# Loads moved behind the first Toeplitz tiles of a fused convolution, adapter and attention kernel

### What is the reference?

```python
x = x + s4d(x, log_dt, C, log_A_real, A_imag, D, length)   # long convolution, masked by length
x = x + lora(x, adapter_ids, base_weight, base_bias, A_w, B_w)
x = x + attention(x, Wq, Wk, Wv, Wo, q_norm_w, k_norm_w, k_cache, v_cache, block_table, cache_seqlens)
x = x + mix(x, weights, condition)

def s4d(u, ...):                       # u [64, 32, 512]
    K = 2.0 * einsum('hn,hnl->hl', Ct, exp(dtA[:, :, None] * arange(512))).real
    y = irfft(rfft(u, 1024) * rfft(K, 1024)[None])[..., :512] + u * D[:, None]
    return y * (arange(512)[None, :] < length[:, None])[:, None, :]

def lora(x, ids, W, bias, A, B):
    return einsum('bsd,od->bso', x, W) + bias + einsum('bsr,bor->bso', einsum('bsd,brd->bsr', x, A[ids]), B[ids])
```

### What was edited?

The loads of `own` (the mask of the adapters), `bias` and `x` are issued after the first four Toeplitz tiles, and that of `norm_w` after the first projection weights. Tile 3 is read from DRAM with 64 partitions, so that it needs no `spread_half`. Tile 2 is spread by VectorE and no longer by ScalarE. VectorE does `spread_half` of tile 0 ahead of the store of the second round of kernels, and those of tiles 4 and 5 ahead of the two halves of `leave_x2(0)`. The products of zeros ahead of convolution 0 are three and no longer four; the two of 512 columns ahead of convolution 2 are gone, and three of 128 columns stand ahead of convolution 1.

```diff
--- before.py
+++ after.py
@@ -55,8 +55,10 @@
 KC_PIECES = NW - W_RING
 NEW_AT = 2
 NH = HK // GH
-DVE_SPREADS = 3,
-SPIN = 7, 6, 4, 2
+DVE_SPREADS = 2, 3
+WHOLE = 3,
+SPIN = 7, 6, 3
+SHORT_SPIN = 3
 EARLY = 3
 LATE = 7
 PSIZE, NPP, PAGES = 32, 16, 64
@@ -221,8 +223,10 @@
     parts_ready = sem("parts_ready")
     rope_angle, rope_trig = sem("rope_angle"), sem("rope_trig")
 
+    rows_in_dram = lambda g: HP if g in WHOLE else QP
+    halves_until = lambda g: sum(n not in WHOLE for n in range(g + 1))
     toep_src = [bass.AP(tensor=io["kpad"], offset=CG * g * (PADK + L) + 1,
-                        ap=[[1, QP], [PADK + L, CG], [1, L + P - QP]]) for g in range(NG)]
+                        ap=[[1, rows_in_dram(g)], [PADK + L, CG], [1, L + P - rows_in_dram(g)]]) for g in range(NG)]
 
     seq_src = bass.AP(tensor=io["ints"].tensor, offset=INT_AT["seq_len"].start, ap=[[1, B], [0, HS], [1, 1]])
     bias_src = bass.AP(tensor=io["bias"].tensor, offset=0, ap=[[1, P], [P, LC], [1, 1]])
@@ -241,7 +245,8 @@
             eng.wait_ge(k_stored[g // (NG // 2)][g // 2 % 2], 32)
         if g == TILES:
             eng.wait_ge(conv_done, 3)
-        eng.dma_start(toep[g][0:QP], toep_src[g]).then_inc(toep_in[g], 16)
+        n = rows_in_dram(g)
+        eng.dma_start(toep[g][0:n, :, 0:L + P - n], toep_src[g]).then_inc(toep_in[g], 16)
 
     def sync(sp):
         sp.dma_start(ssm, io["ssm"].rearrange("p (a b) -> p a b", a=5)).then_inc(ssm_in, 16)
@@ -254,20 +259,20 @@
         sp.wait_ge(zeros_set, 1)
         sp.dma_start(io["kpad"][:, 0:PADK], zeros[0:S, :]).then_inc(pad_stored, 16)
         sp.dma_start(wb, io["wb_t"].rearrange("(c p) o -> p c o", p=P)).then_inc(lora_in, 16)
-        sp.dma_start(own, io["own"].rearrange("p (b s) -> p b s", b=B)).then_inc(own_in, 16)
-        sp.dma_start(bias, bias_src, allow_slow_non_contiguous=True).then_inc(bias_in, 16)
-        sp.dma_start(norm_w, io["norm_w"].unsqueeze(0).broadcast_to([P, 2, D])).then_inc(norm_in, 16)
         store_kernels(sp, 0, 0)
-        sp.dma_start(x1, io["x"].rearrange("p (g l) -> p g l", g=NG)).then_inc(x_in, 16)
         sp.wait_ge(pad_stored, 16)
         for g in range(NG // 2):
             load_toep(sp, g)
+        sp.dma_start(x1, io["x"].rearrange("p (g l) -> p g l", g=NG)).then_inc(x_in, 16)
+        sp.dma_start(own, io["own"].rearrange("p (b s) -> p b s", b=B)).then_inc(own_in, 16)
+        sp.dma_start(bias, bias_src, allow_slow_non_contiguous=True).then_inc(bias_in, 16)
         store_kernels(sp, 1, 0)
 
         def load_w(n):
             sp.dma_start(m.wqkv[:, n * LC * L:(n + 1) * LC * L], io["wqkv"][W_ORDER[n]]).then_inc(m.w_in[n], 16)
 
         load_w(0)
+        sp.dma_start(norm_w, io["norm_w"].unsqueeze(0).broadcast_to([P, 2, D])).then_inc(norm_in, 16)
         for g in range(NG // 2, TILES - 1):
             load_toep(sp, g)
         load_w(1)
@@ -372,7 +377,10 @@
 
     def spread_kernels(eng, copy, g):
 
-        eng.wait_ge(lower_half, g + 1)
+        if g in WHOLE:
+            eng.wait_ge(toep_in[g], 16)
+        else:
+            eng.wait_ge(lower_half, halves_until(g))
         copy(toep[g][HP:P, :, 0:L], toep[g][0:HP, :, HP:L + HP]).then_inc(spread[by_dve(g)], 1)
 
     def rows_of(part):
@@ -411,7 +419,7 @@
         store_kernels(act, 1, 1)
         act.wait_ge(at_turned, 1)
         act.activation(a_t.rearrange("p c n -> p (c n)"), p_at[:], ACT.Copy).then_inc(at_ready, 1)
-        for g in range(3):
+        for g in range(2):
             spread_kernels(act, copy, g)
         leave_x1t(act, copy, 0)
         leave_x1t(act, copy, 1)
@@ -501,8 +509,8 @@
         leave_kernels(0)
         angles(1)
         weights(1)
+        spread_half(dve, 0)
         leave_kernels(1)
-        spread_half(dve, 0)
 
         def finish_x1(part):
 
@@ -518,27 +526,28 @@
             tt(hm[:, k].rearrange("p (b q) -> p b q", b=B), p_h[k].rearrange("p (b q) -> p b q", b=B),
                own[:, :, 0:HS], ALU.mult).then_inc(h_masked, 1)
 
-        def leave_x2(k):
+        def leave_x2(k, i):
 
             n = LC // 2
-            for i in range(2):
-                dve.wait_ge(z_done, 2 * k + i + 1)
-                tt(m.x2t[:, k, n * i:n * (i + 1)], bank[i][:, 0:n * P].rearrange("p (c n) -> p c n", c=n),
-                   wide(bias[:, n * i:n * (i + 1)], [P, n, P], 2), ALU.add).then_inc(m.x2t_ready, 1)
-
-        for g in range(1, 4):
-            spread_half(dve, g)
+            dve.wait_ge(z_done, 2 * k + i + 1)
+            tt(m.x2t[:, k, n * i:n * (i + 1)], bank[i][:, 0:n * P].rearrange("p (c n) -> p c n", c=n),
+               wide(bias[:, n * i:n * (i + 1)], [P, n, P], 2), ALU.add).then_inc(m.x2t_ready, 1)
+
+        spread_half(dve, 1)
+        spread_half(dve, 2)
+        spread_kernels(dve, dve.tensor_copy, 2)
         spread_kernels(dve, dve.tensor_copy, 3)
         dve.wait_ge(keep_ready, 1)
         dve.wait_ge(x_in, 16)
         finish_x1(0)
         finish_x1(1)
-        spread_half(dve, 4)
         dve.wait_ge(own_in, 16)
         mask_h(0)
         dve.wait_ge(bias_in, 16)
-        leave_x2(0)
-        for g in range(5, NG):
+        for i in range(2):
+            spread_half(dve, 4 + i)
+            leave_x2(0, i)
+        for g in range(6, NG):
             spread_half(dve, g)
 
         def second_half(step):
@@ -548,15 +557,16 @@
                 leave_x1t(dve, dve.tensor_copy, 2)
             elif step == 3:
                 mask_h(1)
-                leave_x2(1)
+                for i in range(2):
+                    leave_x2(1, i)
 
         return second_half
 
     def tensor(pe):
-        def keep_busy(n):
+        def keep_busy(n, blocks=LC):
 
             for _ in range(n):
-                pe.matmul(bank[7][:], zeros, wide(zeros, [P, LC, P], 1), start=True, stop=True)
+                pe.matmul(bank[7][:, 0:blocks * P], zeros, wide(zeros, [P, blocks, P], 1), start=True, stop=True)
 
         pe.wait_ge(zeros_set, 1)
         for f in range(2):
@@ -620,8 +630,8 @@
         pe.wait_ge(xr_ready, 2)
         keep_busy(SPIN[2])
         convolve(0)
+        keep_busy(SHORT_SPIN, 1)
         convolve(1)
-        keep_busy(SPIN[3])
         convolve(2)
         convolve(3)
         turn_x1(0)
```

### Where does the old version spend its time?

How to read it: one execution, slowest core, us unless ns; L and a number is a source line. 1 busy time by engine, 2 the same in 40 slices (tenths; PEclk the granted TensorE clock), 3 DMA queues, 4 the chain that set the end, 5 groups by cost and what they waited for, 6 DMA issues and landing times.

```text
span 379.9 us, 6250 instructions; the slowest of 8 cores (374.4 to 379.9 us)
## 1 busy us (share of the span) xinstructions
PE 367.3 (97%) x2110; PEld 246.5 (65%) x2110; DVE 197.7 (52%) x572; ACT 193.0 (51%) x548; POOL 156.0 (41%) x270
## 2 busy tenths in 40 slices
PE   8869999999999999999999999999999999999995
PEld 3435756644454453777777777787877877777773
DVE  5855556345445435677766667676766661002001
ACT  5142474388878853555656666655666661000000
POOL 6685844275765350866270726455370000000000
PEclk9896999999999999999999999999999999999999
DMA  7788907699999033054224070604149790000000
GB/s 131 228 198 242 307 6 204 199 286 301 290 332 369 13 103 121 8 216 120 103 56 168 3 221 2 221 3 167 55 131 339 211 393 36 0 0 28 2 0 28
DMA packets 21785, 55.45 MB, mean 146 GB/s; under 512 B 3225, under 2 KB 12250, under 8 KB 19194
## 3 DMA queue, kind: packets, MB, share of 16 engines
q1 hardware_dynamic: 15690, 35.57, 30.2%
q0 software_dynamic: 5600, 19.43, 15.1%
q10 hardware_dynamic: 464, 0.06, 0.1%
HBM read 54.45 MB, written 0.61 MB: 145 GB/s over the span
## 4 chain that ended last, share of the span: by engine, by line
PE 59%; DVE 1%; issue 0%; ACT 0%
PE bank L917 15%; PE bank L931 15%; PE bank L893 14%; PE bank L902 7%; PE bank L919 4%; PE bank L903 2%; PE bank L873 1%; PE bank L939 1%; PE bank L881 0%; ACT sm_t L1014 0%; DVE sm_t L1091 0%; DVE x L1118 0%; DVE new_v L1071 0%; DVE sm_t L1103 0%; DVE rope L1079 0%
## 5 line engine op out<-in xcount | busy, mean ns | idle before, releaser
L847 PE MATMUL bank<-wqkv,keys 128*128 128x512 f32 x160 | 72.2, 594 | 0.0
L1014 ACT ACTIVATE sm_t<-sm_t,nm_t 128x544 f32<-128x544 f32 x64 | 47.8, 748 | 40.3 <-DVE nm_t L1096 40.0
L917 PE MATMUL bank<-pt_t,wqkv 128*128 128x128 f32 x512 | 67.7, 275 | 0.0
L780 POOL COPY keys<-wqkv 128x256 f32 x112 | 43.1, 434 | 56.5 <-issue 56.5
L893 PE MATMUL bank<-keys,q 128*128 128x512 f32 x128 | 66.2, 600 | 0.0
L1022 ACT ACTIVATE pt_t<-bank 128x512 f32<-128x512 f32 x64 | 37.7, 589 | 50.8 <-PE bank L903 50.6
L917 PEld LDWEIGHTS bank<-pt_t,wqkv 128*128 128x128 f32 x512 | 62.2, 192 | 0.8
L931 PE MATMUL bank<-wqkv,q 128*128 128x512 f32 x128 | 55.6, 595 | 0.0
L902 PEld LDWEIGHTS bank<-ident,sm_t 128*128 128x128 f32 x256 | 31.8, 141 | 34.2 <-issue 31.4
L931 PEld LDWEIGHTS bank<-wqkv,q 128*128 128x128 f32 x128 | 39.3, 308 | 15.8 <-DVE q L1109 0.8
L1091 DVE CUSTOM_DVE_ANT_0 sm_t<-bank,rope,fmax_t 128x512 f32<-128x512 f32 x64 | 47.6, 744 | 0.1
(11 more groups left out here) (155 smaller groups left out, 477.0 us busy)
## 6 DMA issues: line engine op xcount, KB each, us to landing
wqkv<-in_wqkv SPq DMA_DIRECT2D x12, 1024.0 KB, 11.9
wqkv<-in_k_pages SPq DMA_DIRECT2D x8, 1024.0 KB, 14.7
wqkv<-in_wo SPq DMA_DIRECT2D x8, 1024.0 KB, 12.5
q<-kpad SPq DMA_DIRECT2D x4, 304.0 KB, 6.4
wqkv<-kpad SPq DMA_DIRECT2D x4, 304.0 KB, 7.9
wqkv<-in_wb_t SPq DMA_DIRECT2D x1, 1024.0 KB, 8.3
keys<-in_xr SPq DMA_DIRECT2D x1, 512.0 KB, 6.3
new_k<-in_x SPq DMA_DIRECT2D x1, 512.0 KB, 4.7
```

The source lines that it names most:

```text
L780: last = pool.tensor_copy(stage[:, b % K_RING, i:i + 1], cache[:, bass.ds(page, 1)])
L847: last = pe.matmul(pJ[u % len(pJ)].rearrange("p g d -> p (g d)"), x[:, c], weights[:, n % W_RING, c], start=(c == 0), stop=(c == LC - 1))
L917: pe.matmul(out, vg[:, b % 2, c, D * g:D * (g + 1)], pt[:, j, P * c:P * (c + 1)], start=(c == 0), stop=False)
L1014: act.activation(sm[:, i % 3], sm[:, i % 3], ACT.Exp, bias=nm[:, i % 3:i % 3 + 1], scale=SCALE, accum_out=den[:, i % 4:i % 4 + 1]).then_in ...
```

### How long did it take before?

| | us |
|---|---|
| median of 3 runs | 381.55 (378.55 to 381.79) |
| profiled execution, its own time | 382.05 |
| its span, slowest core (core 4) | 379.9 |
| spans of the 8 cores | 374.4 to 379.9 |
| TensorE busy | 367.3 (97%) |
| VectorE busy | 197.7 (52%) |
| ScalarE busy | 193.0 (51%) |
| GpSimd busy | 156.0 (41%) |

### Did it help?

The edit saved 0.75% of the run time.

The kernel after took 378.88 us (median of 20 runs, 376.5 at the lowest) against 381.88 us for the kernel before in the same sessions: a ratio of 0.9925, with a 95% interval of 0.9907 to 0.9942, or 2.2 to 3.6 us less. Ratios here leave disturbed executions out, and so are not always the quotient of the medians beside them. The profiled execution took 378.14 us, with a span of 376.0 us on its slowest core (core 0; the cores lie between 371.7 and 376.0 us).

A forecast was written before the change was run, and what follows sets the result against it. The first 44 us, where TensorE waits for Toeplitz tiles or fills waits with zeros, were taken as the bound. Convolution 3 ending 4.5 us earlier, less 0.5 us for tiles 4 and 5, gave 4 us: 377.5 us, range 374.5 to 380.5.

The forecast's parts named there:

- The term of the loads: First kernel stores, ahead of the tiles: with own, bias and norm out of the queue before them, 1.5 to 2 us less.
- The term of the zeros: Ahead of convolution 2: zeros gone, VectorE's last spread near 31.9 us the limit, 2.4 us gained; short zeros cost 0.5 to 1.
- The copies: Spreading before the convolutions: moves from ScalarE (three at 1.84 us) to VectorE, tile 3 without half spread (1.46 us); no gain stated.
- third term: Spreading moves from ScalarE to VectorE and tile 3 needs no half spread; durations of 1.84 and 1.46 us, no gain stated.
- The second stores behind a half spread: Before tile 0: ScalarE stores the second round before spreading it, and that store now follows a half spread; about 1 us back.
- The front: First 44 us, up to convolution 3: it should end near 32 us, 4.5 us earlier than 36.5 us.
- the low clock: TensorE in the convolutions: a low clock may hold for all four; 1 us taken back.
- the rival that the prediction named: Before projection 0: tiles 4 and 5 land near 44 us, it starts 4 us later, about 385.5 us; no separate chance.

### Why was the prediction right, and what in it was not?

The prediction was 377.5 us, with 374.5 to 380.5 us as its range; measured were 378.88 us against 381.88 us before. Direction and range held, the likeliest gain (4 us) was 1 us too large, and the time fell within 1%, to which it had given 0.42, and not below, to which it had given 0.50. In part the right time is luck: two terms were wrong in opposite directions.

**The main cause of the measured outcome is the order of the loads.** With x and the three small loads (the adapters' mask, bias, norm weights) moved and nothing else, the kernel took 377.28 us, a ratio of 0.9888 (0.9859 to 0.9916); with the three small loads alone moved, 378.28 us, 0.9905 (0.9875 to 0.9935). They had stood ahead of the 8 KB stores of the first convolution kernels, on which every Toeplitz tile waits. The wait for these stores fell from 2.1 to 5.7 us to 0.8 to 2.6 us over the eight cores. The Trainium skill, page "DMA: Bandwidth & Descriptors", section "Queues, rings and completion order", says that each DMA engine takes the descriptors of a ring in order. The trace agrees for SyncE's half of the stores, whose first packet started 0.8 to 4.8 us after its issue with the loads in front and 0.8 to 0.9 us without them. But ScalarE's half, in a queue without these loads, was held up as long (0.9 to 4.9 us, then 0.8 to 1.0 us), so that how the loads hold up the stores stays open. How busy the engines are explains little: with x still ahead of the tiles they were 42 to 95% busy between 14 and 16 us, hardly less than before (48 to 118%, a packet counted whole where it starts), and the tiles were issued at 14.9 to 15.8 us all the same. The same page, section "Rules for kernel authors", says that a last dimension that is not contiguous becomes one descriptor for each element. The trace fits this for the bias, 2 KB in 512 elements: it took 9.9 us, and 568 of the 617 packets of under 512 B that left the first 24 us with the moved loads are of 4 B. What of the gain is the bias's was not run.

**The term of the loads was mis-sized.** The prediction took 1.5 to 2 us for it; alone it measured 4.3 us (1.12% of 381.9 us, by the interval 3.2 to 5.4 us). On the mean core the gain was 2.1 us over the timed executions (376.4 to 374.3 us), near the forecast. Missing was what an earlier tile does to TensorE's clock and to the difference between cores, of which the slowest counts. Before, TensorE waited up to 4.7 us for the first tile, and the granted clock then lay at 0.50, the level of 1.2 GHz, during part of the convolutions on six of eight cores; the two products of zeros ahead of convolution 2 took 3.78 us on the slowest core. With the loads moved the wait was 0.6 us at most, the clock 1.00 through the convolutions on all eight cores, and the same products took 1.98 us. That the wait brought the clock down is argued from this order of events; no run held the wait and changed the clock. For it speaks that the two cores whose wait was 0.2 and 1.0 us kept 1.00 before, and the six with 1.5 to 4.7 us did not; that it is not all, that after the whole change the cores with 3.1 and 3.5 us fell and another with 3.1 us did not. The Trainium skill, page "TensorE: Matmul & The Clock Gate", section "What's actually happening", says that low is the default and activity releases it. The traces fit this, as the low level came behind waits. Over the timed executions the slowest core took on average 3.1 us more than the mean core before (379.5 and 376.4 us), and 1.6 us more with the loads alone moved (375.9 and 374.3 us). The whole change kept little of this: 2.8 us more (377.0 and 374.1 us).

**The term of the zeros did not show behind the others.** The prediction took 2.4 us for the two products that no longer stand ahead of convolution 2, and gave back 0.5 to 1 us for the three short ones, which took 0.94 us. Alone the new zeros brought 0.44% (0.16 to 0.72%), or 1.7 us, and 2.1 us in the stretch of the convolutions. But with the old zeros put back into the kernel after the ratio stayed at 0.9930 (0.9906 to 0.9954). With the rest in place the term is worth nothing measurable, and at most 1.3 us by the intervals; half of what it gains at the front is lost again in the wait for tile 4.

**The copies were a loss, where the prediction had silently counted a gain.** Its terms with a price are 2.4 us and 1.5 to 2 us won, and 1 us, 0.5 to 1 us and 1 us given back, together 0.9 to 1.9 us. It came to 4.5 us all the same, so that 2.6 to 3.6 us were left to its third term, the spreading that moves to VectorE and the half spread that tile 3 no longer needs, for which it stated durations but no gain. The second stores behind a half spread it had put at 1 us lost. Tile 3, the moved copy and the new orders together, and nothing else, cost 0.44% (0.25 to 0.62%), 1.7 us: ScalarE issues part of the second stores before it spreads tile 0, and so waits for the first tile. So the copies were counted 3.3 to 4.3 us too high and the loads 2.3 to 2.8 us too low. These errors offset each other, which is why the sum came out near the measured gain. With the moved loads the first tile is there almost at once, and putting the second store back in front did not change the time: 0.9922 (0.9894 to 0.9950).

**The front was gained as forecast.** The prediction had convolution 3 end near 32 us on the slowest core, 4.5 us earlier, with 1 us taken back because the low clock might hold for all four convolutions. On the core where it ended last it went from 36.5 to 31.8 us, and on the mean core from 33.9 to 29.7 us. The clock was 1.00 through the four convolutions on six of eight cores and had a mean of 0.73 on the other two, so that the low clock, for which 1 us was taken back, was kept on these two alone.

**What was gained there was partly given back, and the rival that the prediction named is the one that took it,** in small. The rival was that tiles 4 and 5 land only near 44 us and projection 0 starts 4 us later. The prediction took 0.5 us for it; it was 0.8 us on the mean core and 2.6 us on the slowest, where tile 4 was there at 37.4 us. These tiles wait for the second stores of 8 KB. Tile 4 was issued at 26.8 to 29.7 us before (mean of the eight cores 28.2 us), at 27.9 to 29.6 us after (28.8 us), and at 26.0 to 28.5 us with the load order alone (27.3 us). Two engines have to spread it before convolution 4 can run. Before, convolution 3 ended late enough to hide this; after, it did not. With the second store first, convolution 3 ended 1.0 us earlier still and the time did not move; with the half spreads of tiles 4 and 5 behind the sums, projection 0 started at once and convolution 4 waited instead, at 0.9915 (0.9894 to 0.9937), and with both at 0.9944 (0.9907 to 0.9981).

Something of the change itself makes tile 4 late. With the second store first, the second stores are issued as early as with the load order alone (19.5 us on the mean core), but tile 4 only at 29.3 us and not at 27.3 us, and what differs among the transfers ahead of it is the read of tile 3, 576 KB where it was 304 KB. That this read takes back part of the gain is a rival that no run tests alone; the prediction counted only what it saves, the half spread. Such a late wait can also cost the clock: on the slowest core of that kernel TensorE waited 3.36 us for tile 4, the granted clock then lay at 0.50, projection 0 took 6.63 us and not 3.60, and the core lost 6.7 us behind the convolutions.

The loads alone bring 1.1%, the zeros alone 0.4%, the copies alone cost 0.4%, and the three together bring 0.75%. Added up they would bring 1.1%, and the four intervals do not exclude it. So the times alone do not show that the parts fail to add up; the traces show the wait in which they meet. Open stays too whether the whole change is truly slower than the loads alone: their intervals (0.9907 to 0.9942 and 0.9859 to 0.9916) overlap by a little. So do those of the loads moved with and without x, which leaves the worth of moving x open. What the loads are worth with the new zeros and copies in place, what an earlier landing of the second stores would bring, and tile 3 read with 32 partitions in the kernel after, were not tried.

### What carries over to other kernels?

Look for the smallest transfer that the next stage waits for, and at what is issued ahead of it: three loads of 258 KB together, needed some 30 us after their issue, cost 0.95%, and a visible block of 3.7 us of waste on TensorE 0.44% (the intervals, 0.65 to 1.25% and 0.16 to 0.72%, overlap by a little). Before summing terms, ask for each where the next wait ends; a gain in one stage counts only until the second chain, here the second stores and tile 4, becomes the last one to end. Give every term of a sum its price: the one without a price here was the one with the wrong sign. Where the slowest core counts, read all cores: a change that takes a wait away can bring the cores together and be worth more than the mean shows.

### What did the runs show of the hardware that was not expected?

- Stores of 8 KB in a busy queue can take nearly as long as a load of 1 MB: the second stores were issued from 19.45 us on and the first pair had landed by 28.05 us (core 0, load order alone changed), while a load of 1,024 KB took 10.2 us in the same stretch.
- Loads issued by SyncE held up a store issued by ScalarE as long as SyncE's own: its first packet started 0.9 to 4.9 us after its issue before, and 0.8 to 1.0 us with the loads moved.
- The cores of one execution, with the same program, started convolution 0 anywhere between 24.1 and 28.6 us before, and between 23.0 and 23.9 us with the loads moved. The wait for the first stores alone spread from 2.1 to 5.7 us before, and from 0.8 to 2.6 us then.
- TensorE's zeros do not cost a fixed time: four matmul records of 512 columns took 1.98 us at granted clock 1.00 and 3.78 us at 0.50.
